# Attention and mixture of experts on one core: another order of each expert's groups, the expert programs without a loop, keys in three fp32r passes, values placed earlier

**Profile.** The page is one execution under the profiler, slowest core; times in us unless marked ns, Lnnn a source line. Parts: engine busy times, 40 slices in busy tenths (PEclk is TensorE's granted clock), DMA queues, the critical chain, the costliest instruction groups (busy, mean ns, idle before and its releaser), DMA issues. The chain is left out here.

```text
span 1581.8 us, 31078 instructions
## 1 busy us (share of the span) xinstructions
PE 1477.9 (93%) x11056; PEld 1309.9 (83%) x11057; DVE 920.4 (58%) x1741; ACT 712.1 (45%) x1425; POOL 833.5 (53%) x951
## 2 busy tenths in 40 slices
PE   8798899999999999899859998999999899999986
PEld 6577788888888888788749988998999789899876
DVE  3767677777778767788665464433233653453361
ACT  2445545555555555565415453433233643342341
POOL 2445455556666556698725566542542855354332
PEclk9999999999999999999959999999999999999999
DMA  7212211122222111222223343432422534333222
GB/s 262 66 63 75 88 59 50 63 72 82 75 75 67 62 66 64 75 93 88 99 80 91 78 88 100 104 83 54 107 58 48 135 90 103 81 94 54 32 35 25
DMA packets 64400, 125.96 MB, mean 80 GB/s; under 512 B 13369, under 2 KB 13785, under 8 KB 63724
## 3 DMA queue, kind: packets, MB, share of 16 engines
q1 hardware_dynamic: 45932, 93.81, 18.2%
q0 software_dynamic: 17920, 29.31, 10.9%
q10 hardware_dynamic: 384, 0.61, 0.1%
HBM read 89.14 MB, written 46.27 MB: 86 GB/s over the span
## 5 line engine op out<-in xcount | busy, mean ns | idle before, releaser
L1503 PEld LDWEIGHTS hidden_ps<-gT,w 128*128 128x128 f32 x2880 | 350.3, 192 | 11.3 <-ACT hT L1408 3.9
L1503 PE MATMUL hidden_ps<-gT,w 128*128 128x256 f32 x2880 | 352.9, 284 | 7.0 <-ACT hT L1408 3.5
L1530 PE MATMUL expert_ps<-w,hT 128*128 128x512 f32 x1440 | 341.0, 396 | 8.1 <-DVE og L1458 8.1
L1530 PEld LDWEIGHTS expert_ps<-w,hT 128*128 128x128 f32 x1440 | 271.9, 191 | 65.9 <-DVE og L1458 8.9
L1283 POOL TENSOR_TENSOR w<-raw,w 128x1024 fp32r<-128x1024 f32 x62 | 152.9, 2514 | 261.5 <-ACT w L1277 261.5
L1433 DVE TENSOR_TENSOR hT<-gl,hT 128x512 fp32r<-128x512 f32 x160 | 125.9, 795 | 249.0 <-ACT hT L1408 225.3
L1406 ACT ACTIVATE gl<-hidden_ps 128x512 f32<-128x512 f32 x160 | 95.7, 598 | 326.6 <-PE hidden_ps L1503 258.6
L1387 POOL DMA_INDIRECT out_dram<-og,idx x78 | 126.0, 1616 | 72.8 <-DVE og L1458 44.0
L1458 DVE TENSOR_SCALAR og<-expert_ps,kept 128x512 f32<-128x512 f32 x80 | 59.3, 749 | 156.4 <-PE expert_ps L1530 147.4
L1416 ACT ACTIVATE gT<-yk 128x256 fp32r<-128x256 f32 x160 | 67.0, 419 | 127.7 <-DVE yk L1444 118.7
L1375 POOL DMA_INDIRECT xg<-normed_tokens,idx x78 | 86.4, 1108 | 56.2 <-POOL idx L1370 30.9
(11 more groups left out here) (184 smaller groups left out, 3079.5 us busy)
## 6 DMA issues: line engine op xcount, KB each, us to landing
raw<-L_ffn_moe_w_dram SPq DMA_DIRECT2D x64, 512.0 KB
normed_tokens<-h SPq DMA_DIRECT2D x128, 65.0 KB
xa<-x_dram SPq DMA_DIRECT2D x32, 256.0 KB, 2.7
xc<-x_dram SPq DMA_DIRECT2D x32, 256.0 KB, 3.0
attended_rows<-x SPq DMA_DIRECT2D x32, 256.0 KB, 2.1
fx<-attended_rows SPq DMA_DIRECT2D x128, 64.0 KB
out_dram<-fx SPq DMA_DIRECT2D x128, 64.0 KB
fx<-qkv_rows_dram SPq DMA_DIRECT2D x1, 1536.0 KB, 6.7
```

The lines of the kernel that those rows point to most:

```text
L1503: last = pe.matmul(pH[:, q, f * W:(f + 1) * W], w1[p][l][:, k, cols], xT[g.s % 2][r][:, k, :], start=k == 0 and n == 0, stop=k == KT - 1 a ...
L1530: last = pe.matmul(pY[:, k, :], hT[par][l][:, f, k * P:(k + 1) * P], w2[p][r][:, f, :], start=f == 0 and n == 0, stop=f == FT - 1 and n == 2)
```

**Timings so far.**

| | before |
|---|---|
| median of 3 | 1587.04 us (1585.8 to 1589.79) |
| profiled execution | 1583.6 us, span 1581.8 us |
| mean granted clock of TensorE | 0.976 |
| TensorE matmul busy | 1477.9 us |
| VectorE, ScalarE, GpSimd busy | 920.4, 712.1, 833.5 us |
| first stage | about 0 to 818 us of the span |
| expert stage | about 819 us to the end |

**Reference program.**

```python
x = x + xattn(layernorm(x), ctx, ctx, Wq, bq, Wk, bk, Wv, bv, Wo, bo)   # causal mask, softmax
x = x + ffn(layernorm(x), ...)
# ffn, on 4096 rows:
q, k, v = split(ln1(h) @ qkv_weight.T)
h1 = h + attention(q, k, v) @ proj_weight.T
t = ln2(h1)
top_p, top_i = top_k(softmax(t @ router_weight), 2)      # 8192 pairs, sorted by expert
xt = up to 1280 rows for each of the 8 experts            # cap = ceil(8192 / 8 * 1.25)
fc2 = gelu(xt @ moe_w1) @ moe_w2                          # 512 -> 1024 -> 512
out = h1 + scatter_add(fc2 * share)
```

**Patch.** Five things are edited. The order of an expert's groups goes from 2, 3, 1, 4, 0 to 3, 2, 1, 0, 4. The loop over pairs of experts is written out on every engine. The keys, before one fp32 product for each piece, are split by ScalarE and VectorE into high and low parts (in the space of the later weights) and multiplied in three fp32r passes. The five value blocks, before one at each of steps 2 to 6, go to steps 2, 2, 3, 4 and 4, and two of them are placed at the head of their step, ahead of the loads of x. In the first stage some work of VectorE and ScalarE changes places within its step, and the last low half of the first expert's weights moves from GpSimd's and VectorE's end of the first stage into the opening of the second.

```diff
-KEY_BANKS = (6, 7, 0, 1, 2, 3, 4, 5)
+KEY_BANKS = (6, 7, 4, 5, 0, 1, 2, 3)
...
-LATE_LOW = {LATE + 11: 6, LATE + 12: 7}
+LATE_LOW = {LATE + 11: 6}
-CHOICES = {..., STEPS - 2: (26, 31, None)}
+VALUES = {2: ((0, 0), (1, 2)), 3: ((2, 2),), 4: ((3, -1), (4, 2))}
+VALUE_BANKS = (4, 5, 4, 6, 5)
+CHOICES = {..., STEPS - 3: (26, 31, None)}
...
# loads and stores
+            def place_values(i, ahead):
+                for b, at in VALUES.get(i, ()):
+                    if (at == -1) == ahead:
+                        sp.wait_ge(s["val_done"], b + 1)
+                        for seq, row, key, n in value_rows(b):
+                            sp.dma_start(va[...], stage[row:row + n, :]).then_inc(va_in[b], 16)
             for i in range(STEPS):
+                place_values(i, True)
                 if 0 < i < NT - 2:
                     load_x(i + 2)
...
+                place_values(i, False)
# ScalarE
+            for k in range(KT):
+                act.wait_ge(keys_in[k], 32)
+                act.activation(cTh[0][:, k, :], cT[:, k, :], ACT.Copy)
+                act.activation(wpj[0][:, k, :], rk[:, k, :], ACT.Copy).then_inc(s["key_hi"], 1)
...
+                turned_first = i % 2 == 1 and LP <= i <= FF
+                if not turned_first:
+                    normed_high(i)        # xT_hi, before always ahead of the copies of pT
...
+                if turned_first:
+                    normed_high(i)
# VectorE
+            for k in range(KT):
+                dve.wait_ge(s["key_hi"], k + 1)
+                dve.tensor_tensor(cTh[1][:, k, :], cT[:, k, :], cTh[0][:, k, :].bitcast(F32), ALU.subtract)
+                dve.tensor_tensor(wpj[1][:, k, :], rk[:, k, :], wpj[0][:, k, :].bitcast(F32), ALU.subtract)\
+                   .then_inc(s["key_lo"], 1)
...
                 f = tile(i, FF + 2)
-                if f is not None:
+                if f is not None and i > LATE:
                     ... den2, rec2 ...    # for i <= LATE now behind the turn of q
...
-                    later(i + 1)
+                    if i % 2 == 1 or not LP <= i + 1 <= FF:
+                        later(i + 1)
...
+                if i % 2 == 0 and LP <= i + 1 <= FF:
+                    later(i + 1)          # at the end of the step
# TensorE
             for k in range(KT):
-                pe.wait_ge(keys_in[k], 32)
-                for n in range(8):
-                    last = pe.matmul(bank("key", n)[:, 0:HC], rk[:, k, m * P:(m + 1) * P], cT[:, k, h * HC:(h + 1) * HC], ...)
+                pe.wait_ge(s["key_hi"], k + 1)
+                for n_pass, (w, c) in enumerate(PASSES):
+                    if n_pass == 1:
+                        pe.wait_ge(s["key_lo"], k + 1)
+                    for n in range(8):
+                        last = pe.matmul(bank("key", n)[:, 0:HC], wpj[w][:, k, m * P:(m + 1) * P],
+                                         cTh[c][:, k, h * HC:(h + 1) * HC], ...)
...
# experts
-TURN = (2, 3, 1, 4, 0)
+TURN = (3, 2, 1, 0, 4)
...
         def pipeline(engine, step):
-            for i in range(PER):
-                step(0, i)
-            with engine.Fori(1, NG // PER) as c:
+            for c in range(NG // PER + 1):
                 for i in range(PER):
                     step(c, i)
-            for i in range(PER):
-                step(NG // PER, i)
...
# GpSimd
+                if isinstance(c, int) and c == 0 and i == GPE:
+                    pool.wait_ge(s["w_lo"], CH)
# VectorE
+                if isinstance(c, int) and c == 0 and i == 4:
+                    low(dve, 0, 0, CH - 1)
```

More of the change, by code:

```diff
@@ L166 @@
                 LATE + 9: (6,), LATE + 10: (7,)}
-LATE_LOW = {LATE + 11: 6, LATE + 12: 7}
+LATE_LOW = {LATE + 11: 6}
 VB = -(-S * SK // P)
-CHOICES = {STEPS - 7: (0, 26, 0), STEPS - 6: (0, 26, 1), STEPS - 5: (0, 26, 2), STEPS - 2: (26, 31, None)}
+VALUES = {2: ((0, 0), (1, 2)), 3: ((2, 2),), 4: ((3, -1), (4, 2))}
+VALUE_BANKS = (4, 5, 4, 6, 5)
+CHOICES = {STEPS - 7: (0, 26, 0), STEPS - 6: (0, 26, 1), STEPS - 5: (0, 26, 2), STEPS - 3: (26, 31, None)}
 COUNTS = {STEPS - 4: (0, 9, 1), STEPS - 3: (9, 18, 1), STEPS - 2: (18, 26, 1), STEPS - 1: (26, 31, 2)}
@@ L182, in psum_jobs, with values @@
     fz, fq, fs, fo, ft, fr = (tile(i, FF + n) for n in range(6))
-    jobs = [("xt", tx, 0, 1)] + [("pt", tp, j, 0) for j in range(4)] + [("p2t", fo, 0, 0)]
+    def values(stage):
+        return [("val", b, 0, 1) for b, at in VALUES.get(i, ()) if at == stage]
+    jobs = values(-1) + [("xt", tx, 0, 1)] + [("pt", tp, j, 0) for j in range(4)] + [("p2t", fo, 0, 0)]
+    jobs += values(0)
     if i % 2 == 0:
@@ L187, in psum_jobs @@
     jobs += [("s2", fs, 0, 1), ("o2", fo, 0, 1)]
-    if 0 <= i - 2 < VB:
-        jobs += [("val", i - 2, 0, 1)]
+    jobs += values(2)
     jobs += [("s", tq, 0, 0), ("qkv", fq, 0, 1),
@@ L201, in own_bank @@
         return 2
-    if kind in ("pt", "val"):
+    if kind == "val":
+        return VALUE_BANKS[t]
+    if kind == "pt":
         return 4 + j % 2
@@ L253, in build_main @@
     wqkv = [sb("wqkv_hi", [P, KT, QKV], F32R), sb("wqkv_lo", [P, KT, QKV], F32R)]
+    cTh = [w[:, :, 0:S * SK] for w in wqkv]
     wpj = [sb("wpj_hi", [P, KT, D], F32R), sb("wpj_lo", [P, KT, D], F32R)]
@@ L316, in build_main @@
         base_out = [sem(f"base_out{n}") for n in range(FX)]
-        names = ("tok_done key_mm key_done val_mm val_done wq_hi wq_lo wo_hi wo_lo piece_hi piece_lo "
+        names = ("tok_done key_hi key_lo key_mm key_done val_mm val_done wq_hi wq_lo wo_hi wo_lo piece_hi piece_lo "
                  "stat_x rstd_x normed_x xt_mm xt_hi xt_lo q_mm q_evac s_mm shifted exp_done rec_done shared pt_mm "
@@ L345, in bank_free @@
             for old, t_old, j_old in ousted[kind, t, j]:
-                pe.wait_ge(*read_out[old](t_old, j_old))
+                if old == "s" and kind != "s" and place[kind, t, j] < 2:
+                    pe.wait_ge(s["shifted"], 2 * t_old + 1)
+                else:
+                    pe.wait_ge(*read_out[old](t_old, j_old))
         def row0(t):
@@ L385, in weight_piece @@
             if n < 4:
-                return n, rqkv[:, n, :], [w[:, n, :] for w in wqkv], qkv_in
-            return n, rpj[:, n - 4, :], [w[:, n - 4, :] for w in wpj], pj_in
+                return n, rpj[:, n, :], [w[:, n, :] for w in wpj], pj_in
+            return n, rqkv[:, n - 4, :], [w[:, n - 4, :] for w in wqkv], qkv_in
         HC = S * SK // 2
@@ L412, in _ @@
             sp.dma_start(rpj, a["proj_rows"]).then_inc(pj_in, 16)
+            def place_values(i, ahead):
[3 more added lines that the diff above has]
+                        for seq, row, key, n in value_rows(b):
+                            sp.dma_start(va[key:key + n, seq, :, :].rearrange("p h d -> p (h d)"),
+                                         stage[row:row + n, :]).then_inc(va_in[b], 16)
             for i in range(STEPS):
+                place_values(i, True)
                 if 0 < i < NT - 2:
                     load_x(i + 2)
[L416 to L421, removed]
                 t = tile(i, LP)
@@ L608, in exponentials, with normed_high @@
                         act.activation(shares, shares, ACT.Exp, scale=SCALE).then_inc(s["exp_done"], 1)
+            def normed_high(i):
+                t = tile(i, 1)
+                if t is not None:
+                    act.wait_ge(s["xt_mm"], t + 1)
+                    need(act, s["q_mm"], 2 * (t // 2))
+                    act.activation(xT[0][:, :, (t % 2) * P:(t % 2 + 1) * P], parts(bank("xt", t)), ACT.Copy)\
+                        .then_inc(s["xt_hi"], 1)
             def high_halves(i):
@@ L845, in write_rows @@
                 chained(dve.tensor_copy(row_table[:, :], token))
-            for t in range(2):
-                stats_x(t)
+            for k in range(KT):
[3 more added lines that the diff above has]
+                   .then_inc(s["key_lo"], 1)
+                if k % 2 == 1:
+                    stats_x(k // 2)
             dve.wait_ge(s["wq_hi"], 1)
@@ L901, in _ @@
                 sooner, later = (low_attended, low_normed) if i % 2 == 0 else (low_normed, low_attended)
+                if i in CHOICES and i < STEPS - 3:
+                    choose(*CHOICES[i])
                 if i in LATE_LOW:
@@ L904, in _ @@
                     weights["low"](dve, 0, 0, LATE_LOW[i])
-                if i in CHOICES:
-                    choose(*CHOICES[i])
                 f = tile(i, FF + 4)
@@ L941, in _ @@
                     dve.transpose(ao, bank("o2", f)).then_inc(s["ao_done"], 1)
-                b = i - 2
-                if 0 <= b < VB:
+                for b, _ in VALUES.get(i, ()):
                     dve.wait_ge(s["val_mm"], b + 1)
@@ L992, in _ @@
                     dve.transpose(hq, parts(bank("qkv", f, 0))).then_inc(s["q_turned"], 1)
+                f = tile(i, FF + 2)
+                if f is not None and i <= LATE:
+                    dve.wait_ge(s["exp2"], f + 1)
+                    need(dve, s["shared2"], f - 1)
```

(29 more changed lines are left out.)

**Effect.** Faster: a run takes 2.8% less time than it did.

| | before | after |
|---|---|---|
| median | 1586.75 us (1585.8 to 1589.79, 4 runs) | 1543.85 us (1541.23 to 1544.54, 4 runs) |
| ratio | | 0.9723, 95% interval 0.9706 to 0.9741 |
| span of the profiled execution | 1581.8 us | 1542.7 us |

A forecast was written before the change was run, and what follows sets the result against it. TensorE was taken to bound the kernel, busy 1477.9 of 1581.8 us. Order 18, loops 2 and first-stage work 15 summed to 35 us of 1587, cut to 30 for returning waits: 1557 us, range 1543 to 1573.

The forecast's parts named there:

- VectorE's sums: First stage: reordered VectorE work attacks 9.1 us of TensorE waits, taken at half.
- waits that would return: Whole kernel: part of the reordering returns as other waits, so 30 us is forecast instead of the summed 35.
- order of the groups: Expert stage: full groups together remove 18.5 us of waits and about 7 of slow clock; net 18 us.
- loops: Expert stage: writing the loops out removes two issue gaps of TensorE, 0.9 and 0.8 us; counted as 2.
- keys: Start: 32 key products, 19.0 us in fp32, take 14 us in three fp32r passes, begun 1.3 later; 3 us less.
- values and copies: Start: values moved into idle places near 45 and 50 us, and probabilities copied first, give about 7 us.
- change of stage: Between first and expert stage: the reordered VectorE work moves 1 to 2 us off it.
- the tail behind the last matmul: Kernel end: an empty group's two scatters wait for the last full one, some 6 us more.
- the low clock behind the waits: Expert stage: work right behind the waits runs slowly; the new order removes about 7 us of slow clock.
- The forecast's way to a loss: All engines stall on instruction loading, and adjacent empty groups leave TensorE waiting for POOL and VectorE: 1595 us; slower 0.03.
- The copies of the probabilities: First stage: copying the probabilities first addresses 10.0 us of waits on them, within the about 7 us with the values.

**Why the prediction was right in its direction and too small in its size.**

The forecast was 1557 us with a gain of 30, range 1543 to 1573; measured were 1543.85 us and a gain of 42.9. By the ratio (0.9723, 0.9706 to 0.9741) the time is 1542.8 us from the median of all four runs of the kernel before (1586.75), just beyond the fast edge of the range, and about half of the interval lies beyond it. What failed are two terms of the sum: the later place of VectorE's sums was taken at half of its waits, about 4.5 us, where 9.9 came, and 5 us were taken off the whole for waits that would return, where the spans show no such loss. Term by term, by the two traces:

| term | forecast | by the traces |
|---|---|---|
| order of the groups 18, loops 2 (expert stage) | 20 | 17.7 |
| keys 3, values and copies 7 (up to tile 14) | 10 | 9.4 |
| VectorE's sums (tile 14 to 31) | about 4.5 | 9.9 |
| change of stage | 1 to 2 | 2.2 |
| taken off for returning waits | -5 | 0 |

The forecast's parts of the first stage add to about 16, and it carried 15 of them. The traces add to 39.1 us, apart from rounding. Another 3.8 us lie between the spans and the medians (42.9): the profiled execution of before took 1583.6 us, 3.2 less than its median, and that of after 0.7 more. That part of the miss is no step of the forecast.

**The main cause of the gain.** The largest part is the order in which the five groups of an expert are taken. Experts with 2 or 3 full groups had a full group alone between empty ones; TensorE, which takes no time for an empty group, then waited for the other engines' work on it, 4.0, 6.4, 5.5 and 2.6 us in the four worst places. In the order 3, 2, 1, 0, 4 the full groups stand together, and the work of VectorE and ScalarE on one group runs beside the matmuls of the next. With the old order put back alone, the kernel took 1559.6 us (ratio 0.9826 against 0.9723), the expert stage (from the first turned group to the end) 756.2 us in place of 739.3, and waits of 11.2 and 8.1 us in total were back. The forecast had 18 us for this term: 16.9 were measured. The two sides of it were also right: the tail behind the last matmul grew by 5.4 us (9.8 to 15.2) where 6 were estimated, and the low clock behind the waits went with them (the last second layers took 22.06 us together, before 13.75 and 11.17), except for one first layer of 13.23 us in place of 11.75.

**Written-out loops: forecast 2 us, on top of the order.** The forecast counted two waits of 0.9 and 0.8 us in the trace before. They are gone, but the two parts do not add: 0.8 us for the loops alone (757.0 to 756.2), 11.9 for the order alone (757.0 to 745.1), 17.7 together. So the two gave 2.3 us less than the 20 that were forecast, although with the new order the loop costs 5.8 us: with it put back alone the expert stage took 745.1 us in place of 739.3, and the kernel 1550.2 us, 8 us more by the ratio. (Five executions with the same expert programs differ by 3.1 us there: the 0.8 lies within that, the 5.8 outside.) In the new order an empty group meets a jump back of the loop, and TensorE stood for 3.8 us there with no engine or transfer named. The profile's queues of instruction transfers show 108 and 56 packets with the loop and 102 and 53 without. The Trainium skill, in "Runtime: NRT & Kernel Launch", section "Instruction fetch mechanics", says that a branch whose target is not held forces a fetch before execution goes on; by that, this stall is such a fetch, and the traces agree as far as the packets and the unnamed wait go. Why it is long at the empty group was not tried. The forecast's way to a loss, straight programs that stall on instruction loading, came at most in small: the unnamed waits of the expert stage are 3.0 us without the loop, 7.5 with it, and 1.7 in the kernel before.

**VectorE's sums behind the turn of q: forecast half of 9.1 us, all of it came.** In 15 steps TensorE waited 0.6 us, before the weighted values, for VectorE, which had made these sums first. All 15 waits went, and the steady part from tile 14 to tile 31 shrank by 9.9 us (368.9 to 359.0). With the old place of the sums alone it took 367.9 us, and the kernel 1550.9 us (ratio 0.9776). No new wait took their place in this part; halving the term had no row behind it.

**Start: forecast 3 for the keys and 7 for values and copies; 9.4 us came, nearly all from the values.** The keys' three passes cost 0.141 us for a product (8 in 1.12 us) against 0.145 forecast (from 237 ns for 512 columns, where the second layers show 232 to 234; that changes the term by less than 0.2 us), and ended 2.8 us earlier (21.2 in place of 24.0). In this execution TensorE then waited 1.7 us for VectorE to take them (0 to 1.7 in six executions). With plain fp32 keys put back alone the turn of x began 0.35 us later and the scores of tile 0 at 36.8 in place of 36.6, while the same three-pass keys began them at 35.5 to 36.6; the kernel took 1540.4 us (ratio 0.971, not to be told from 0.9723). So the 3 us of the keys did not come; that a shorter phase was booked without the evacuation behind it is part of the reason, as far as the 1.7 us go. The values gave 7.6 us by the traces: put back to one block a step, the scores of tile 4 began at 90.4 us in place of 82.8 (the kernel took 1550.6 us, ratio 0.9748, 0.9723 to 0.9772). TensorE stood idle for 2.6 and 3.3 us between 22 and 36 and between 36 and 50 us, against 0.9 and 1.3 with the blocks in the waits. The granted clock was 0.88, 0.89 and 0.81 in these stretches and from 50 to 60 us, against 1.00; of the two levels, 1.2 and 2.4 GHz, TensorE had the lower one for part of them. In the kernel before, also with one block a step, it was 1.00, 1.00 and 0.83, and tile 0 to tile 4 took longer (55.7 us against 53.8), so how much of the 7.6 us is the clock stays open. The remaining 1.8 us of the 9.4 were not assigned.

**The copies and the deduction.** Waits did come back, but at another place than the forecast's sum had them. The copies of the probabilities, which the forecast counted at 10.0 us of waits, gave nothing: those waits are still 9.0 us, and the moves brought five new ones, 3.0 us in all, on VectorE's low half in front of the weighted values. With the old order of these copies and of the low half alone the five are gone, waits of 9.3 and 1.9 us stand before the probabilities' matmuls, and the kernel took 1541.7 us (ratio 0.9699). So what returned was about as large as what these moves took away, inside the 7 us for values and copies; the 5 us taken off the other terms as well had nothing behind them.

**The change of stage.** 2.2 us came where 1 to 2 were forecast; the wait for the first gathered rows is 6.3 us in place of 7.7. This part was not put back alone.

A check on the fp32 price: the row of before has 0.59 us for a product of 308 columns, 4.2 times the 0.141 of one fp32r pass. The Trainium skill, in "FP8 and Floating Point Precision", section "TensorE Precision Notes", has true fp32 as four passes through the array; the traces agree.

**What to carry to other kernels.**

In a pipeline whose steps can be empty for the engine that bounds it, put the full steps next to each other: read which were empty from the missing matmuls, and look at the wait and the low clock behind each isolated one. When a wait of the bounding engine recurs in every step and names an instruction that merely stands behind another nobody waits for yet, count it whole: here all 9.1 us came. When two engines' work changes places within a step, look for the new wait where the delayed work is used: here 3.0 us appeared there, and the move gave nothing. A shorter phase may give only what the next engine's evacuation leaves of it, and two changes at the same place (an empty step, a jump back of a loop) have to be tried together and apart.

**What the runs showed of the hardware that was not expected.**

- At a jump back of a loop TensorE stood for 0.8 to 2 us at a full group and for 3.8 us at an empty one, with nothing named; programs without the loop also had one such wait of 1.7 to 2.2 us in four of five executions, at a full group. The loop's kernels had more instruction packets (108 and 56) than the straight ones (102 and 53).
- A scatter-add whose rows are all left out still takes its full 1.57 us of GpSimd (1.56 for a full one). Behind the full one VectorE could write the rows' buffer again only 4.9 us after that scatter's start, and the next scatter began 5.6 us after it.
- Idle time in a stretch did not by itself give its granted clock: from 36 to 50 us TensorE stood idle for 3.3 us with 0.89 granted in one kernel and for 5.3 us with 1.00 in another, and both had a low clock (0.81 and 0.83) in the 10 us behind, where they stood idle for under 0.5 us.
